# First attention of a two-layer language model: mask products on quarters of TensorE's array, values of two key tiles in one block, and three memsets on another engine

## The chip, the cores and the metric

The kernel runs on one core of a Trainium2 chip. The metric is the device time of one launch in microseconds (us); lower is better. The times of before are the median, lowest and highest of three runs.

## The reference

A forward pass of two layers over 8 x 512 tokens of width 256: token embedding of low rank, causal attention with 16 heads of 16 and rotary positions, a feed-forward with 8 experts behind a router, then a second, windowed attention and a second mixture of experts. The change is in the first attention:

```python
Q = _apply_rope(Q, cos, sin)
K = _apply_rope(K, cos, sin)
scores = jnp.einsum('bhsd,bhtd->bhst', Q, K) / jnp.sqrt(jnp.float32(D_K))
causal = jnp.tril(jnp.ones((S, S), dtype=bool))
scores = jnp.where(causal[None, None], scores, -jnp.inf)
attn = jax.nn.softmax(scores, axis=-1)
out = jnp.einsum('bhst,bhtd->bhsd', attn, V)
```

## The kernel before

The program is a row of blocks: `front` (embedding, queries, keys, values), the first attention `attend_pairs`, the first feed-forward, the projections of the second layer, the second attention, and the second feed-forward. Semaphores are counted up and waited for; the order on each engine is the order of the code.

**Units.** `attend_pairs` walks over 32 units, each of four heads of one batch (`HG = 4`). The four heads stand as two pairs: `g` picks the half of the 128 rows of TensorE's array, `tile_position=(64 * g, 0)`, so that two products run at once on 64x128 tiles, and `q` picks the plane of the buffers. A unit has six intervals, n = 0 to 5.

**Two rounds of scores.** In round A (`query_scores`, L1442) the queries of tile i are against all keys up to it, 128 to 512 columns; DVE takes the maximum of each row (`maxima`, L1562). The maxima are turned on PE (`turn_top`, L1482), split into two terms on DVE (`top_rows`), written to memory by SyncE and read back into two more rows of the unit's query buffer, against which the key buffer holds rows of -1. In round B (`key_scores`, L1462), three units later, the keys of tile j are against all queries from it on, with the maxima subtracted by these rows; ACT takes the exponential (`exps`, L1530), which lands in `prob`, transposed as the values need it.

**Masks.** The tile on the diagonal gets -1e30 above the diagonal by products of its own, in bf16, that add to the scores (L1458 in round A, L1478 in round B). `half[r, part, :]`, 64 rows by 128, is the identity shifted by 64 columns for `part` 1 and zero elsewhere; `later` and `sooner` hold the masks as 64 rows by 128 columns for each `part`. So each score product of a pair is followed by two mask products, one per `part`, on the same half of the rows, four in all with both halves.

```python
for part in range(2):
    for g in range(2):
        r = slice(64 * g, 64 * g + 64)
        mm = pe.matmul(psS[:, bank, g, col + cols - P:col + cols], half[r, part, :], later[r, part, :],
                       start=False, stop=True, tile_position=(64 * g, 0), skip_group_check=True)
```

**Values.** `values(w, j)` (L1500) multiplies the values of key tile j (17 columns, padded to 32) with the exponentials of its four heads at once, each head at its own 32 columns of the array: `tile_position=(0, VW * h)`, tiles of 128x32. The operands are plain f32, so the trace has two instructions for each. `turn_out` (L1489) transposes the sums back, and DVE divides (`normalise`).

**Banks.** Scores of both rounds go through a ring of three pairs of PSUM banks, `psS` (`RING = 3`). A group of scores waits until the group three places before it has been read, by DVE in round A and by ACT in round B (`bank_free`).

**Order on PE.** Step u has the intervals of unit u in round A and of unit u - 3 in round B in turn. Values of key tiles 0 and 1 of unit u - 3 come at n = 4 and 5, those of tiles 2 and 3 of unit u - 4 at n = 0 and 1; the turn of the maxima stands at n = 1, that of the output at n = 3.

**Buffers of keys.** Six units are kept (`Pairs`, `LOADED = 6`). Each buffer is filled with -1 once, before its first load, by `dve_minus_rows` (L169): the first three (`EARLY`) in `front`, the other three at the start of steps 1, 2 and 3 in the attention, ahead of the maxima of that step (L1596). SyncE waits for the memset before it starts a unit's eight loads (`sp_scores_in`, L172), and stands in order: maxima of unit u - 1 out, loads of unit u + 2, maxima back.

**Beside it.** POOL brings the weights of the last feed-forward in, splits them into two terms (`split`, L2023 to L2044) and writes them out, one piece for each unit; piece u waits for the maxima of unit u - 1 (L1401).

Of the kernel before, what the change touches and what calls it, by code (L numbers as in the profile page):

```python
# [17 lines left out]
P = 128  # L18
F32 = mybir.dt.float32
# [136 lines left out]
class Pairs:  # L156


    LOADED, EARLY, QROWS = 6, 3, 48
# [6 lines left out]
        self.s_out = [k.sem(f"out{n}") for n in range(2)]  # L166
        self.s_minus = k.sem("minus")

    def dve_minus_rows(self, dve, at):  # L169
        dve.memset(self.ka[:, at].bitcast(F32), -1.0).then_inc(self.s_minus, 1)  # L170

    def sp_scores_in(self, sp, u):  # L172
        b, hg = divmod(u, NHG)
# [13 lines left out]
def front(nc, a, res, ident, marks, s_got, pairs, va):  # L187
# [10 lines left out]
    with ExitStack() as ctx:  # L198
# [18 lines left out]
        part, s_out = pairs.part, pairs.s_out  # L217
# [264 lines left out]
        def _(dve):  # L482
# [39 lines left out]
                                  part[:, b % 2, :, 0, tok].bitcast(F32), ALU.subtract).then_inc(s["l"], 1)  # L522

            for at in range(pairs.EARLY):
                pairs.dve_minus_rows(dve, at)
            dve.wait_ge(s["w2"], 48)
            dve.bn_stats(w_stats[0:R3, :], w2s[0:R3, :]).then_inc(s["w2c"], 1)
            dve.wait_ge(s["w2c"], 1)
# [840 lines left out]
def attend_pairs(nc, pairs, m_dram, ident, marks, va, split):  # L1369
# [4 lines left out]
    NU = B * NHG  # L1374
    RING, AHEAD = 3, 2
# [6 lines left out]
    with ExitStack() as ctx:  # L1382
# [13 lines left out]
        @block.gpsimd  # L1396
        def _(pool):
            piece, n_pieces = split
            for u in range(n_pieces):
                if u >= 1:  # L1400
                    pool.wait_ge(s["max"], 6 * u)  # L1401
                piece(pool, u)
# [31 lines left out]
        def _(pe):  # L1434
# [7 lines left out]
            def query_scores(u, n):  # L1442
                bank = bank_free("A", u, n)
                if n == 0:
                    pe.wait_ge(s_load[u % LOADED], 16 * 8 * (u // LOADED + 1))
                i = (0, 1, 2, 2, 3, 3)[n]
                cols = P * (i + 1)
                for q in (range(2) if n < 2 else (n % 2,)):
                    col = 256 * q if n < 2 else 0
                    for g in range(2):  # L1450
                        r = slice(64 * g, 64 * g + QROWS)
                        pe.matmul(psS[:, bank, g, col:col + cols], qa[r, u % LOADED, q, P * i:P * (i + 1)],  # L1452
                                  ka[r, u % LOADED, q, 0:cols], start=True, stop=True, tile_position=(64 * g, 0),
                                  skip_group_check=True)
                    for part in range(2):
                        for g in range(2):
                            r = slice(64 * g, 64 * g + 64)
                            mm = pe.matmul(psS[:, bank, g, col + cols - P:col + cols], half[r, part, :], later[r, part, :],  # L1458
                                           start=False, stop=True, tile_position=(64 * g, 0), skip_group_check=True)
                mm.then_inc(s["scoresA"], 1)  # L1460

            def key_scores(v, n):  # L1462
                bank = bank_free("B", v, n)
                if n == 0:
                    pe.wait_ge(s_m_in[v % 2], 32 * (v // 2 + 1))
                j = (0, 0, 1, 1, 2, 3)[n]
                cols = S - P * j
                for q in (range(2) if n >= 4 else (n % 2,)):
                    col = 256 * q if n >= 4 else 0
                    for g in range(2):  # L1470
                        r = slice(64 * g, 64 * g + QROWS + MROWS)
                        pe.matmul(psS[:, bank, g, col:col + cols], ka[r, v % LOADED, q, P * j:P * (j + 1)],  # L1472
                                  qa[r, v % LOADED, q, P * j:S], start=True, stop=True, tile_position=(64 * g, 0),
                                  skip_group_check=True)
                    for part in range(2):
                        for g in range(2):
                            r = slice(64 * g, 64 * g + 64)
                            mm = pe.matmul(psS[:, bank, g, col:col + P], half[r, part, :], sooner[r, part, :],  # L1478
                                           start=False, stop=True, tile_position=(64 * g, 0), skip_group_check=True)
                mm.then_inc(s["scoresB"], 1)  # L1480

            def turn_top(v):  # L1482
# [30 lines left out]
            for u in range(NU + 4):  # L1513
                for n in range(6):
                    if u < NU:
                        query_scores(u, n)
                    if 0 <= u - 3 < NU:
                        key_scores(u - 3, n)
                    if n == 1 and 0 <= u - 1 < NU:
                        turn_top(u - 1)  # L1520
                    if n >= 4 and 0 <= u - 3 < NU:
                        values(u - 3, n - 4)
                    if n <= 1 and 0 <= u - 4 < NU:
                        values(u - 4, n + 2)
                    if n == 3 and 0 <= u - 4 < NU:
                        turn_out(u - 4)

# [33 lines left out]
        def _(dve):  # L1561
# [30 lines left out]
                                  rec[:, w % 2].unsqueeze(3).to_broadcast([P, TG, HG, DK]), ALU.mult).then_inc(s["norm"], 1)  # L1592

            for u in range(NU + 4):
                if pairs.EARLY <= u + AHEAD < LOADED:
                    pairs.dve_minus_rows(dve, u + AHEAD)  # L1596
                for n in range(6):
                    if u < NU:
                        maxima(u, n)
                    if n == 1 and 0 <= u - 1 < NU:  # L1600
                        top_rows(u - 1)
                    if n == 3 and 0 <= u - 4 < NU:
                        normalise(u - 4)
# [1398 lines left out]
```

## Time and profile before

| what | value |
|---|---|
| median of three runs | 1602.35 us (1602.24 to 1608.82) |
| profiled execution | 1604.96 us, span 1603.2 us, mean clock 0.9 |
| busy in the span | PE 1296.3 us (81%), DVE 856.1 (53%), ACT 663.0 (41%), POOL 630.6 (39%) |
| first attention, first and last score group | 119.9 us, 464.5 us |
| mask products, round A (L1458) and round B (L1478) | 1024 and 1024, 77.5 and 73.4 us busy |
| maxima on DVE (L1574) | 192, 196.0 us busy |

The span is from the first to the last instruction; the execution's own time is 1.8 us longer. PE's busy time is the union of its products. Products overlap, and their ends are modelled, so what a product costs is read from the starts of successive groups in the timeline. A row of the timeline joins successive instructions of one line on one engine. The forms read rows x columns of the weights, then partitions x elements of the moving operand: `64*128 64x128 bf16` is a product with 64 rows and 128 columns of the array in use that moves 128 columns. Products on bf16 or on f32 as the scores use it take a cycle a column, the two instructions of a plain f32 product two each.

### The profile page before, as it was taken

How to read it: one execution, taken by the hardware profiler on the slowest of the kernel's cores; microseconds unless marked ns; L12 is line 12 of the kernel's file. 1: busy time of each engine (PE TensorE's matmuls, PEld its weight loads, DVE VectorE, ACT ScalarE, POOL GpSimd, SP SyncE). 2: the span in 40 equal slices, each digit the busy share in tenths (PEclk: the TensorE clock that was granted, in tenths of full speed). 3: DMA queues.
4: the chain of work that ended last, by engine and by line, in shares of the span. 5: the costliest groups of instructions: out<-in, count | busy, mean ns of one | idle time of the engine just before them, and what ended most of it. 6: DMA issues, size and time to landing. Idle time of an engine off the chain costs nothing. (4 is left out here: it accounts for less than half of the span.)

```text
span 1603.2 us, 31400 instructions
## 1 busy us (share of the span) xinstructions
PE 1296.3 (81%) x10719; PEld 1006.9 (63%) x10720; DVE 856.1 (53%) x1797; ACT 663.0 (41%) x1260; POOL 630.6 (39%) x569
## 2 busy tenths in 40 slices
PE   6878999999978959827996666128996999989997
PEld 3655555555547747725775456118995788878886
DVE  4987677767627849975553554103432333333332
ACT  3872555555555544412443433003332333333332
POOL 6856655554022205774000001770002454544553
PEclk9995999999989977867998788658997999999998
DMA  1678877776200025545443110000017534365331
GB/s 50 197 256 267 249 234 235 233 230 201 52 15 1 1 75 171 181 123 115 112 93 105 40 53 8 7 1 26 26 40 264 128 52 123 56 196 130 50 55 22
DMA packets 122872, 179.38 MB, mean 112 GB/s; under 512 B 26052, under 2 KB 83820, under 8 KB 122772
## 3 DMA queue, kind: packets, MB, share of 16 engines
q1 hardware_dynamic: 94212, 117.15, 24.2%
q0 software_dynamic: 28560, 60.91, 14.4%
q8 instruction: 61, 1.00, 0.3%
q14 instruction: 39, 0.32, 0.1%
HBM read 104.73 MB, written 74.31 MB: 112 GB/s over the span
## 5 line engine op out<-in xcount | busy, mean ns | idle before, releaser
L1574 DVE TENSOR_REDUCE att_top<-att_psS 128x4 f32<-128x512 f32 (+2 forms) x192 | 196.0, 1036 | 83.1 <-PE att_psS L1458 83.1
L2725 POOL DMA_INDIRECT out<-ffn1c_y,ffn1c_table x72 | 113.9, 1582 | 180.5 <-ACT ffn1c_y L2838 106.2
L2714 POOL DMA_INDIRECT ffn1c_rows<-normed_rows,ffn1c_table x72 | 71.0, 986 | 151.6 <-DVE ffn1c_gate L2886 127.9
L2866 DVE TENSOR_TENSOR ffn1c_hid<-ffn1c_psG,ffn1c_sil 128x512 f32<-128x512 f32 x72 | 49.8, 692 | 145.5 <-PE ffn1c_psG L2766 145.5
L1545 ACT ACTIVATE att_prob<-att_psS 128x1024 f32<-128x1024 f32 (+1 forms) x96 | 84.6, 883 | 94.6 <-PE att_psS L1478 94.4
L1452 PE MATMUL att_psS<-pairs_ka,pairs_qa 48*128 48x384 f32 (+3 forms) x512 | 107.6, 430 | 8.3 <-PEq L198 4.0
L1545 ACT ACTIVATE pairs_part<-att_psS 128x1024 f32<-128x1024 f32 (+1 forms) x96 | 84.5, 883 | 67.0 <-PE att_psS L1478 66.7
L1472 PE MATMUL att_psS<-pairs_qa,pairs_ka 50*128 50x256 f32 (+3 forms) x512 | 99.8, 402 | 12.0 <-DVE att_top L1574 12.0
L2766 PE MATMUL ffn1c_psG<-ffn1c_w_h,ffn1c_xh 128*128 x288 | 97.8, 421 | 11.9 <-DMA ffn1c_w_l<-experts_lo 6.1
L1452 PEld LDWEIGHTS att_psS<-pairs_ka,pairs_qa 48*128 48x128 f32 x512 | 52.3, 200 | 72.9 <-issue 47.5
L2602 DVE TENSOR_TENSOR ffn1b_act_f<-ffn1b_psG,ffn1b_sil 128x256 f32<-128x256 f32 x64 | 27.2, 425 | 125.4 <-remote 67.2
L2545 PE MATMUL ffn1b_psG<-ffn1s_xh,ffn1s_w_h 128*128 (+1 forms) x256 | 55.7, 301 | 45.4 <-issue 40.0
L2766 PE MATMUL ffn1c_psG<-ffn1c_w_l,ffn1c_xh 128*128 x288 | 90.7, 397 | 0.0
L2766 PE MATMUL ffn1c_psG<-ffn1c_w_h,ffn1c_xl 128*128 x288 | 90.6, 396 | 0.0
L2374 POOL DMA_INDIRECT slots<-ffn1b_entry,ffn1b_sloti x64 | 62.1, 971 | 46.4 <-DVE ffn1b_sloti L2442 27.2
L2830 ACT CAST ffn1c_hh<-ffn1c_psH 128x512 fp32r<-128x512 f32 x72 | 42.3, 587 | 86.2 <-PE ffn1c_psH L2777 86.2
L1458 PE MATMUL att_psS<-m_later,m_half 64*128 64x128 bf16 x1024 | 77.5, 235 | 0.0
L2823 ACT ACTIVATE ffn1c_sil<-ffn1c_psG 128x512 f32<-128x512 f32 x72 | 43.1, 598 | 75.1 <-PE ffn1c_psG L2766 75.1
L2857 DVE TENSOR_TENSOR ffn1c_xl<-ffn1c_psX,ffn1c_xh 128x256 fp32r<-128x256 f32 x72 | 30.6, 425 | 81.4 <-ACT ffn1c_xh L2816 80.4
L1478 PE MATMUL att_psS<-m_sooner,m_half 64*128 64x128 bf16 x1024 | 73.4, 225 | 0.0
L1324 DVE TENSOR_REDUCE att_top<-att_psA 128x2 f32<-128x768 f32 (+3 forms) x64 | 51.3, 813 | 41.4 <-PE att_psA L1207 40.5
L1294 ACT ACTIVATE att_prob<-att_psB 128x384 f32<-128x384 f32 (+4 forms) x112 | 48.9, 471 | 57.8 <-PE att_psB L1221 57.3
(413 smaller groups left out, 3614.1 us busy)
## 6 DMA issues: line engine op xcount, KB each, us to landing
prep_raw<-in_w_all POOLq DMA_DIRECT2D x27, 512.0 KB, 4.7
experts_hi<-prep_hi POOLq DMA_DIRECT2D x27, 512.0 KB, 3.8
experts_lo<-prep_lo POOLq DMA_DIRECT2D x27, 512.0 KB, 6.1
ffn1c_w_h<-experts_hi SPq DMA_DIRECT2D x8, 1536.0 KB
ffn1c_w_l<-experts_lo SPq DMA_DIRECT2D x8, 1536.0 KB
qkv_near<-near_keys SPq DMA_DIRECT2D x32, 320.0 KB, 4.3
q_parts<-pairs_part SPq DMA_DIRECT2D x8, 1024.0 KB
k_parts<-pairs_part SPq DMA_DIRECT2D x16, 512.0 KB
```

The source lines that it names most:

```text
L1324: dve.tensor_reduce(dst, src, AX.X, ALU.max).then_inc(s["max"], 1)
L1452: pe.matmul(psS[:, bank, g, col:col + cols], qa[r, u % LOADED, q, P * i:P * (i + 1)], ka[r, u % LOADED, q, 0:cols], start=True, stop=True, ...
L1458: mm = pe.matmul(psS[:, bank, g, col + cols - P:col + cols], half[r, part, :], later[r, part, :], start=False, stop=True, tile_position=(6 ...
L1472: pe.matmul(psS[:, bank, g, col:col + cols], ka[r, v % LOADED, q, P * j:P * (j + 1)], qa[r, v % LOADED, q, P * j:S], start=True, stop=True ...
L1478: mm = pe.matmul(psS[:, bank, g, col:col + P], half[r, part, :], sooner[r, part, :], start=False, stop=True, tile_position=(64 * g, 0), sk ...
L1545: act.activation(dst, src, ACT.Exp, scale=0.25).then_inc(s["exp"], 1)
L1574: dve.tensor_reduce(dst, src, AX.X, ALU.max).then_inc(s["max"], 1)
L2374: pool.indirect_dma_start(out=self.dram["table"], in_=self.entry[:, t, n, :], in_offset=None, out_offset=bass.IndirectOffsetOnAxis(ap=self ...
L2545: mm = pe.matmul(psG[:, hb % 2, g, 0:TT], w[:, g, c, cols], x[:, c, bass.ds(i * TT, TT)], start=(q == 0), stop=(q == 5))
L2714: pool.indirect_dma_start(out=rows[:, t.buf, :], out_offset=None, in_=dram["rows"], in_offset=bass.IndirectOffsetOnAxis(ap=table[:, t.valu ...
L2725: pool.indirect_dma_start(out=rows_out, in_=y[:, t.buf, :], in_offset=None, out_offset=bass.IndirectOffsetOnAxis(ap=table[:, t.value:t.val ...
L2766: mm = pe.matmul(psG[:, t.par, g, :], x[:, t.par, P * c:P * (c + 1)], w[:, bass.ds(at, 1), col:col + F1], start=(q == 0), stop=(q == 5))
```

## The change

Three things change in the first attention.

- Each mask product uses only the 64 output partitions on which its `part` of `half` is not zero: weights of 64x64 at `tile_position=(64 * g, 64 * part)`. Of the columns it takes those that the mask can reach: in round A all 128 for part 0 and the last 64 for part 1, in round B the first 64 for part 0 and all 128 for part 1.
- The values of key tiles 0 and 1 both come at n = 5, those of tiles 2 and 3 both at n = 1.
- The last three key buffers are filled with -1 by POOL, at the start of its part of the attention, ahead of its first fetch.

```diff
-    def dve_minus_rows(self, dve, at):
-        dve.memset(self.ka[:, at].bitcast(F32), -1.0).then_inc(self.s_minus, 1)
+    def minus_rows(self, eng, at):
+        eng.memset(self.ka[:, at].bitcast(F32), -1.0).then_inc(self.s_minus, 1)
...
         @block.gpsimd
         def _(pool):
             piece, n_pieces = split
+            for at in range(pairs.EARLY, LOADED):
+                pairs.minus_rows(pool, at)
             for u in range(n_pieces):
...
                             r = slice(64 * g, 64 * g + 64)
-                            mm = pe.matmul(psS[:, bank, g, col + cols - P:col + cols], half[r, part, :], later[r, part, :],
-                                           start=False, stop=True, tile_position=(64 * g, 0), skip_group_check=True)
+                            m = slice(64 * part, 64 * part + 64)
+                            mm = pe.matmul(psS[m, bank, g, col + cols - P + 64 * part:col + cols], half[r, part, m],
+                                           later[r, part, 64 * part:], start=False, stop=True,
+                                           tile_position=(64 * g, 64 * part), skip_group_check=True)
...
-                            mm = pe.matmul(psS[:, bank, g, col:col + P], half[r, part, :], sooner[r, part, :],
-                                           start=False, stop=True, tile_position=(64 * g, 0), skip_group_check=True)
+                            m = slice(64 * part, 64 * part + 64)
+                            mm = pe.matmul(psS[m, bank, g, col:col + 64 + 64 * part], half[r, part, m],
+                                           sooner[r, part, 0:64 + 64 * part], start=False, stop=True,
+                                           tile_position=(64 * g, 64 * part), skip_group_check=True)
...
-                    if n >= 4 and 0 <= u - 3 < NU:
-                        values(u - 3, n - 4)
-                    if n <= 1 and 0 <= u - 4 < NU:
-                        values(u - 4, n + 2)
+                    if n == 5 and 0 <= u - 3 < NU:
+                        values(u - 3, 0)
+                        values(u - 3, 1)
+                    if n == 1 and 0 <= u - 4 < NU:
+                        values(u - 4, 2)
+                        values(u - 4, 3)
...
             for u in range(NU + 4):
-                if pairs.EARLY <= u + AHEAD < LOADED:
-                    pairs.dve_minus_rows(dve, u + AHEAD)
                 for n in range(6):
```

On PE, the end of a steady unit before, from its last interval but one. The first size of an output is its partitions; L1452 and L1472 are scores of the two rounds, L1458 and L1478 their masks, L1507 values, one row for each key tile:

```order
L1472 MATMUL att_psS<-pairs_qa,pairs_ka 128x256 x2
L1478 MATMUL att_psS<-m_sooner,m_half 128x128 x4
L1507 MATMUL att_psO<-pairs_part,values 32x512 x4
L1452 MATMUL att_psS<-pairs_ka,pairs_qa 128x512 x2
L1458 MATMUL att_psS<-m_later,m_half 128x128 x4
L1472 MATMUL att_psS<-pairs_qa,pairs_ka 128x128 x2
L1478 MATMUL att_psS<-m_sooner,m_half 128x128 x4
L1472 MATMUL att_psS<-pairs_qa,pairs_ka 128x128 x2
L1478 MATMUL att_psS<-m_sooner,m_half 128x128 x4
L1507 MATMUL att_psO<-pairs_part,values 32x384 x4
L1452 MATMUL att_psS<-pairs_ka,pairs_qa 128x128 x2
```

The same place with the change (L1454 and L1476 scores, L1461 and L1483 masks, L1513 values):

```order
L1476 MATMUL att_psS<-pairs_qa,pairs_ka 128x128 x2
L1483 MATMUL att_psS<-m_sooner,m_half 64x64 x2
L1483 MATMUL att_psS<-m_sooner,m_half 64x128 x2
L1513 MATMUL att_psO<-att_prob,values 32x512 x4
L1513 MATMUL att_psO<-att_prob,values 32x384 x4
L1454 MATMUL att_psS<-pairs_ka,pairs_qa 128x128 x2
L1461 MATMUL att_psS<-m_later,m_half 64x128 x2
L1461 MATMUL att_psS<-m_later,m_half 64x64 x2
L1454 MATMUL att_psS<-pairs_ka,pairs_qa 128x128 x2
```

The four products of a mask group are now two on 64 partitions with 64 columns and two with 128, and both blocks of values stand behind the last interval.

On DVE, the start of the attention before (L1574 maxima, L170 the memset, L1580 and L1582 the rows of maxima):

```order
L1574 TENSOR_REDUCE att_top<-att_psS 128x4 x2
L1574 TENSOR_REDUCE att_top<-att_psS 128x2 x4
L170 MEMSET pairs_ka 128x1024
L1574 TENSOR_REDUCE att_top<-att_psS 128x4 x2
L1580 CAST att_topT<-att_psM 16x128
L1582 TENSOR_TENSOR att_topT<-att_psM,att_topT 16x128
L1574 TENSOR_REDUCE att_top<-att_psS 128x2 x4
```

On POOL with the change, from the start of its part of the attention (L2029 fetches, L2045 and L2047 split):

```order
L1396 UNCONDITIONAL_BRANCH
L170 MEMSET pairs_ka 128x1024 x3
L2034 MEMSET prep_one 128x1
L2029 DMA prep_raw<-in_w_all 128x1024 x2
L2045 TENSOR_TENSOR prep_hi<-prep_raw,prep_one 128x1024
L2047 TENSOR_TENSOR prep_lo<-prep_raw,prep_hi 128x1024
```

The three memsets have left DVE, where they stood ahead of the maxima of three steps, and stand in a row ahead of POOL's first fetch.

## Rows read from the trace of the kernel before

**Rows 1.** Stretches of the first attention: ramp, rise of the clock, one steady unit
```profile
core 0: us, PE busy (x) PEld busy (x) DVE busy (x) ACT busy (x) POOL busy (x), PEclk, DMA share, GB/s
127.50:135.00 7.50, 6.77 (x56) 3.83 (x50) 7.19 (x10) 0.00 (x0) 7.04 (x7) 0.50 0.55 168
...
142.00:155.00 13.00, 12.27 (x105) 7.68 (x105) 6.94 (x9) 4.69 (x5) 10.54 (x8) 0.51 0.96 298
300.30:310.60 10.30, 9.87 (x141) 5.79 (x135) 7.24 (x10) 5.74 (x7) 5.92 (x5) 1.00 0.76 246
```

**Rows 2.** Timeline of PE, one steady unit: start us, us to the last end, what
```profile
302.58 0.29 PE L1478 MATMUL att_psS<-m_sooner,m_half 64*128 64x128 bf16 x4
302.79 0.28 PE L1486 MATMUL att_psM<-m_ident,att_top 128*16 128x128 f32 x1
303.00 0.45 PE L1507 MATMUL att_psO<-att_prob,values 128*32 128x128 f32 x8
303.39 0.44 PE L1452 MATMUL att_psS<-pairs_ka,pairs_qa 48*128 48x384 f32 x2
...
305.13 0.44 PE L1472 MATMUL att_psS<-pairs_qa,pairs_ka 50*128 50x384 f32 x2 [0.43 <-DVE att_top L1574]
...
307.17 0.29 PE L1478 MATMUL att_psS<-m_sooner,m_half 64*128 64x128 bf16 x4
307.39 1.09 PE L1507 MATMUL att_psO<-pairs_part,values 128*32 128x512 f32 x8
308.41 0.50 PE L1452 MATMUL att_psS<-pairs_ka,pairs_qa 48*128 48x512 f32 x2
...
308.85 0.31 PE L1472 MATMUL att_psS<-pairs_qa,pairs_ka 50*128 50x128 f32 x2
309.00 0.29 PE L1478 MATMUL att_psS<-m_sooner,m_half 64*128 64x128 bf16 x4
309.10 0.31 PE L1472 MATMUL att_psS<-pairs_qa,pairs_ka 50*128 50x128 f32 x2
...
310.27 0.33 PE L1452 MATMUL att_psS<-pairs_ka,pairs_qa 48*128 48x128 f32 x2
310.44 0.29 PE L1458 MATMUL att_psS<-m_later,m_half 64*128 64x128 bf16 x4
310.54 0.31 PE L1452 MATMUL att_psS<-pairs_ka,pairs_qa 48*128 48x128 f32 x2
```

**Rows 3.** Timeline of DVE in the same unit
```profile
302.49 1.23 DVE L1574 TENSOR_REDUCE att_top<-att_psS 128x4 f32<-128x1024 f32 x1 [1.00 <-PE att_psS L1458]
...
304.14 1.80 DVE L1574 TENSOR_REDUCE att_top<-att_psS 128x2 f32<-128x768 f32 x2
306.33 0.26 DVE L1589 RECIPROCAL att_rec<-att_psM 128x16 f32<-128x16 f32 x1 [0.39 <-PE att_psM L1495]
...
307.06 1.20 DVE L1574 TENSOR_REDUCE att_top<-att_psS 128x2 f32<-128x1024 f32 x1
```

**Rows 4.** Timeline of PE: transposes of the second attention; router products of the first feed-forward
```profile
753.30 0.49 PE L1271 MATMUL att_psM<-m_ident,att_outT 96*128 96x96 f32 x4
753.63 0.23 PE L1220 MATMUL att_psB<-bands_mask_k,bands_idb 128*128 128x144 bf16 x1
...
509.58 0.62 PE L1708 MATMUL ffn0a_psH<-ffn_xh,ffn0a_ws_lo 128*128 128x512 f32 x2
510.04 0.62 PE L1708 MATMUL ffn0a_psR<-ffn_xh,ffn0a_wr_hi 128*8 128x512 f32 x2
510.50 0.62 PE L1708 MATMUL ffn0a_psR<-ffn_xl,ffn0a_wr_hi 128*8 128x512 f32 x2
```

**Rows 5.** Memset on DVE (timeline), memset on POOL (its line), POOL's fetch (timeline)
```profile
127.62 0.91 DVE L170 MEMSET pairs_ka<- 128x1024 f32 x1 [0.16 <-issue]
...
L272 POOL MEMSET values<- x1: 519/519/519, 1.8 to 1.8; 128x512 f32 x1
...
310.61 0.54 POOL L2023 DMA_DIRECT2D prep_raw<-in_w_all  x1 [3.98 <-DVE att_top L1574]
```

More of the change, by code:

```diff
@@ L524, in _ @@
             for at in range(pairs.EARLY):
-                pairs.dve_minus_rows(dve, at)
+                pairs.minus_rows(dve, at)
             dve.wait_ge(s["w2"], 48)
```

## The prediction

> **What bounds the kernel now.** I read the profile's page for where each stage lies, then the stretches of the first attention, then one unit of it on TensorE and on VectorE. The stretches [rows 1] show two parts. Up to about 142 us only query scores exist: DVE is busy 7.19 us of 7.50 in one stretch of it and PE waits for it, at the lower clock (0.50, 1.2 GHz). From 155 us on the clock is granted in full (2.4 GHz) and PE is busy 9.87 us of 10.30, with DVE at 7.24, ACT at 5.74 and POOL at 5.92. So PE sets the pace, and a unit (four heads of one batch) takes 10.3 us.
>
> Inside a unit [rows 2] I read starts, not durations, because products overlap: what a group costs is the time from its start to the next group's. Two score products with 128 columns take 0.15 us to the masks, and the four mask products 0.10 to the next scores. There are 16 such pairs of groups in a unit (8 of query scores, 8 of key scores). The same four mask products take 0.22 when the values come next and 0.21 when the turn of the maxima comes next: products on halves of the array's rows are then followed by products that use all rows, and the next group starts some 0.12 later. Two more places show such a step. The turn of the maxima is one product of 128 columns; four transposes in a row cost 0.33 for 96 columns each [rows 4], 0.083 apiece, so 0.11 for 128, yet the values after it start 0.21 later [rows 2]. Both use all 128 rows; only the values stand at four column positions, and they start 0.10 late. Going back costs too: values on 128 columns need 4 x 128 cycles, 0.21 us, and take 0.39; on 512 columns 0.85, and take 1.02. I read the excess of 0.17 as 0.10 to run out and some 0.07 for weights that were not loaded under other work.
>
> **The masks, into quarters.** Per group the change removes nothing from the count (four products, four weight loads), lets the four run at once, and cuts two of them to 64 columns. It saves one round of 128 columns, 0.05 us. But scores stay on 64x128 tiles and masks now stand on 64x64 tiles, so every pair of groups changes the shape of the tiles twice. The trace of before has no step from 64x128 to 64x64. From below the price is nothing: the narrow router products (8 of 128 columns of the array) follow full-width ones at 0.46 us, like their neighbours [rows 4], so a narrow product as such is free; but they use one position only. From above it is the 0.12 of rows 2. The nearest row is the turn of the maxima before the values, where the rows in use stay the same and column positions appear: 0.10. I take 0.10 for each change.
>
> What these rows show has a name in the Trainium skill, page "TensorEngine Tiling (Array Packing)", section Tiling Modes: it lists 64x128 and 64x64 as different configurations and says "Changing tiling mode (not just tile) drains the TensorE". The trace agrees at the steps named above (0.10 to 0.12), and no row shows this one. By the rule the sum is the one below, without it rival 1. The same page's Restrictions say that column tiling switches the fast load of weights off, which would put the mask's loads nearer the upper end of my bounds; no row here shows a 64-column load.
>
> Per steady unit:
> - scores to masks: run out once more, 16 x 0.10 = +1.60.
> - masks to the next group: now 0.10 us. Then 0.05 for one round, 0.10 to run out, 0.06 for weights (that of the values, 0.07, rounded down for the shorter element): 0.21. Five groups a unit already pay 0.21 to 0.22 (three stand before values, one before the turn of the maxima, one before the turn of the output). The other 11 x 0.11 = +1.21.
> - scores behind a change take 0.17 to their masks (310.27 to 310.44) instead of 0.15 [rows 2]: 16 instead of 5 of them, +0.22.
>
> **Values of two key tiles together.** Two of four blocks of values stand behind another block instead of behind masks. Their masks pay a change anyway, so only the block's own run-out goes, 0.10 for a weight load of about 0.05: 2 x -0.05 = -0.10. The exponentials that they need were done an interval earlier, so no new wait comes with them. What the merge moves: between the maxima of two key intervals PE now has less of its own work, and DVE has none less. DVE works from 302.49 to 308.3 almost without a break [rows 3], and PE already waits 0.43 for it once [rows 2]. With PE slower by 3 us a unit this wait goes under: -0.43. With PE faster it would grow, which is the first rival's case.
>
> **The rows of -1.** DVE drops three memsets of 0.91 us, two of them in the stretch that DVE bounds, each ahead of the maxima that the transfer of the next unit waits for. POOL takes them on: 128x512 takes 0.519 there, so 128x1024 about 1.0, 3.1 us in all before its first fetch. POOL waits 3.98 us in each unit for DVE before the next piece [rows 5], and its pieces end before the stage does, so nothing shows of it. On SP the loads of the fourth unit come behind the first rows of maxima, as before, and PE's wait for them is a transfer's in a stretch with the DMA queues full (0.96 [rows 1]). The gain lies between 0 and 2.7 (three times 0.91); I take 1, since the transfers there stay full.
>
> **Sum.** 1.60 + 1.21 + 0.22 - 0.10 - 0.43 = +2.50 us per unit, 10.3 to 12.8. All 32 units have key scores after 142 us and 29 have query scores there, so 30.5 units: +76. With -1 at the front, +75 on the profiled execution's 1604.96: 1680. The median of the three runs is 2.6 below that execution, so **1677 us**. Bounds: weights wholly hidden, 16 x -0.06 x 30.5 = -29, 1648; 0.12 per change (27 added) and 0.10 for weights, +36, 1713.
>
> **Rivals.**
> 1. Quarters need no run-out (faster). For: the rows in use stay 64, and the router products changed width for nothing [rows 4]. Against: turn of the maxima to values, 0.10 with the same rows. It decides if the step costs under about 0.03. PE would save 16 x 0.05 and 2 x 0.17 of the merged values, 1.15 us a unit. But DVE's chain from the maxima of the second interval to those of the fifth is 5.4 us of work [rows 3], and PE's own work beside it, 5.8 now (302.58 to 308.85 less the wait [rows 2]), shrinks to about 5, so a good part comes back as waits: -0.4 to -0.9 a unit, 1573 to 1590, **1583**. If the quarters' weights are also uncovered (0.06 x 16), nothing is left: about 1602.
> 2. Half the price: the way in costs 0.10 and the way back is covered by the next scores' weight load, which is uncovered today too. 1.21 shrinks to near 0: +1.25 a unit, **1638**.
> 3. The clock comes late. It stood at 0.50 through the ramp, though PE was busy 6.77 of 7.5 us in one stretch, and rose by 155 us, when values had joined the scores [rows 1]. In the changed kernel the products stand further apart, and no row tells whether it rises at the same point. A unit at 1.2 GHz costs some 7 us more (columns, 5.6 us, and uncovered weights, 1.6, take twice as long); ten of them give **1750**.
> 4. The order built from the change does show quarters, merged values and POOL's memsets, so the case that nothing changes is left out.
>
> **How the numbers follow.** My forecast has 0.69: three steps in the trace cost 0.10 to 0.12, with rows changed or not. Rival 1 has 0.17 as a gain and 0.04 where the weights eat it, rival 2 0.06, rival 3 0.04. Half a per cent, 8 us, is about what can be told from no change here. Faster by more than that 0.17, within it 0.04, slower 0.79. The range takes the forecast's bounds (nearly all of 0.69), rival 2 and the no-gain case: 1600 to 1715.
>
> **What would show it.** In the changed kernel's trace: a unit of 12.8 us instead of 10.3, 0.25 from 128-column scores to masks instead of 0.15, and 0.21 from masks to scores instead of 0.10; PE's wait for the maxima gone; DVE's share of the stage near 0.57; other stages as before. I am wrong if the masks follow the scores at 0.15 still, or if the gap is right and the unit is not: then something else hid it. If the clock is 0.50 after 160 us, rival 3 holds. If the ramp is shorter by more than 3 us, I undervalued the memsets.

## The result and the profile after

The changed kernel takes 1799.33 us (median of 10 runs, 1780.06 to 1805.81), the kernel before on the same chip 1604.68 (10 runs, 1599.45 to 1680.33): a ratio of 1.119, with a 95% interval of 1.114 to 1.124. The forecast of 1677 had the direction right and the size wrong by 122 us, and the range of 1600 to 1715 doesn't hold the result. A few executions of before (1680, 1805 and 1809 us) and of e3_memsets (1794 and 1798) took longer, the last four at a mean clock of 0.77, in a stretch that no kept trace shows; the ratios, and the median of e3_memsets below, leave them out.

From the profiled execution after (1802.37 us, span 1800.6, mean clock 0.795), the page's busy times and the rows of its 40 slices of 45 us that show PE and the clock:

```profile
PE 1516.4 (84%) x10719; PEld 1076.9 (60%) x10720; DVE 863.1 (48%) x1794; ACT 667.0 (37%) x1260; POOL 634.7 (35%) x572
...
PE   6879999999999988779549967562599699999997
...
PEclk9975566566565589977769977685699799999999
```

PE's busy time grew by 220 us, that of DVE, ACT and POOL by 7 at most. From the fourth slice to the fourteenth PE is at 9, yet its clock at 5 or 6. That is the first attention: its first scores and its last masks start at 117.6 and 655.1 us, 537.5 apart, against 344.8 before (119.9 to 464.7). These 192.7 us are nearly all of the 197.4 by which the span grew; what follows the stage takes 1145.5 us, against 1138.5.

Stretches of the first attention after, to be read against [rows 1]. The third to the seventh row cut one steady unit into five; the eighth is the whole unit, the last most of the stage:

```profile
core 0: us, PE busy (x) PEld busy (x) DVE busy (x) ACT busy (x) POOL busy (x), PEclk, DMA share, GB/s
127.50:135.00 7.50, 7.50 (x57) 3.81 (x55) 6.99 (x10) 0.00 (x0) 7.02 (x7) 0.50 0.72 234
142.00:155.00 13.00, 13.00 (x93) 6.27 (x97) 6.85 (x8) 5.29 (x6) 10.34 (x9) 0.50 0.97 287
300.30:303.40 3.10, 3.10 (x22) 1.67 (x20) 1.65 (x3) 1.23 (x2) 0.00 (x0) 0.50 0.86 192
303.40:306.80 3.40, 3.40 (x30) 1.83 (x30) 2.02 (x3) 1.02 (x1) 0.00 (x0) 0.50 0.25 43
306.80:310.30 3.50, 3.50 (x22) 0.93 (x22) 0.59 (x1) 0.60 (x1) 2.51 (x3) 0.51 0.39 125
310.30:313.70 3.40, 3.40 (x45) 1.90 (x41) 1.40 (x2) 1.14 (x2) 3.10 (x3) 1.00 0.06 25
313.70:317.10 3.40, 3.40 (x31) 1.66 (x30) 1.94 (x4) 1.63 (x3) 0.30 (x1) 0.50 0.89 315
300.30:317.30 17.00, 17.00 (x135) 8.03 (x133) 7.60 (x10) 5.82 (x8) 5.92 (x5) 0.60 0.49 141
190.00:600.00 410.00, 410.00 (x3200) 193.19 (x3192) 182.43 (x240) 141.23 (x168) 121.95 (x103) 0.60 0.44 128
```

A unit takes 17.07 us instead of 10.3, and the clock explains most of it. Before, it stood at 1.00 without a break from 155 us to the end of the stage. Now it first rises at 156.7 us, hardly later than before, and is 1.00 for 3.4 us of each unit and 0.50 for the rest, unit after unit, always at the same place. PE shows no idle time at all, so nothing in the columns of busy time tells this; PEclk does.

PE's timeline over that place, after (L1454 and L1476 scores, L1461 and L1483 masks, L1513 values), against [rows 2]:

```profile
306.04 0.48 PE L1476 MATMUL att_psS<-pairs_qa,pairs_ka 50*128 50x128 f32 x2
306.44 0.32 PE L1483 MATMUL att_psS<-m_sooner,m_half 64*64 64x64 bf16 x4
306.70 0.47 PE L1476 MATMUL att_psS<-pairs_qa,pairs_ka 50*128 50x128 f32 x2
...
307.35 3.13 PE L1513 MATMUL att_psO<-pairs_part,values 128*32 128x512 f32 x16
310.41 0.33 PE L1454 MATMUL att_psS<-pairs_ka,pairs_qa 48*128 48x128 f32 x2
310.67 0.24 PE L1461 MATMUL att_psS<-m_later,m_half 64*64 64x128 bf16 x4
310.85 0.33 PE L1454 MATMUL att_psS<-pairs_ka,pairs_qa 48*128 48x128 f32 x2
...
315.12 0.69 PE L1454 MATMUL att_psS<-pairs_ka,pairs_qa 48*128 48x384 f32 x2
315.74 0.32 PE L1461 MATMUL att_psS<-m_later,m_half 64*64 64x128 bf16 x4
```

At full clock (310.41) the scores with 128 columns take 0.26 to the masks, and the masks 0.18 to the next scores; I had forecast 0.25 and 0.21. At half clock the same two steps take 0.40 and 0.26 (306.04 to 306.44 to 306.70). The clock rises at 310.3, at the end of 3 us of value products, and falls 3.4 us later, after a run of scores and masks in turn.

Who waits, in the whole kernel after:

```profile
DVE att_top L1582 <- PE att_psS L1461: 247.4, 150, 4.4
...
ACT att_prob L1553 <- PE att_psS L1483: 180.0, 92, 24.1
ACT pairs_part L1553 <- PE att_psS L1483: 152.9, 88, 4.0
```

All three wait for PE's masks. The order of work isn't in question; PE itself is slow.

### The profile page after: what moved, and what is told of

Its sections match the earlier page's. It is cut to its first block and busy times, and to the rows that moved or that the text cites. A ratio compares the mean times of both kernels' runs of the same rounds, so it can differ in the third digit from the quotient of the medians.

```text
span 1800.6 us, 31400 instructions
## 1 busy us (share of the span) xinstructions
PE 1516.4 (84%) x10719; PEld 1076.9 (60%) x10720; DVE 863.1 (48%) x1794; ACT 667.0 (37%) x1260; POOL 634.7 (35%) x572
## 5 line engine op out<-in xcount | busy, mean ns | idle before, releaser
L1582 DVE TENSOR_REDUCE att_top<-att_psS 128x4 f32<-128x512 f32 (+2 forms) x192 | 200.1, 1047 | 250.3 <-PE att_psS L1461 247.4
L1454 PE MATMUL att_psS<-pairs_ka,pairs_qa 48*128 48x384 f32 (+3 forms) x512 | 143.2, 556 | 6.9 <-PEq L198 4.0
L1476 PE MATMUL att_psS<-pairs_qa,pairs_ka 50*128 50x256 f32 (+3 forms) x512 | 140.6, 546 | 0.0
L1454 PEld LDWEIGHTS att_psS<-pairs_ka,pairs_qa 48*128 48x128 f32 x512 | 62.3, 240 | 74.8 <-issue 50.7
L2029 POOL DMA_DIRECT2D prep_raw<-in_w_all x27 | 14.8, 547 | 233.8 <-DVE att_top L1582 224.6
L1476 PEld LDWEIGHTS att_psS<-pairs_qa,pairs_ka 50*128 50x128 f32 x512 | 65.7, 252 | 27.6 <-issue 2.8
L1483 PE MATMUL att_psS<-m_sooner,m_half 64*64 64x64 bf16 (+1 forms) x1024 | 76.9, 267 | 0.0
L1461 PE MATMUL att_psS<-m_later,m_half 64*64 64x128 bf16 (+1 forms) x1024 | 72.6, 259 | 0.0
L1513 PE MATMUL att_psO<-att_prob,values 128*32 128x128 f32 (+3 forms) x512 | 71.6, 707 | 0.0
L1513 PE MATMUL att_psO<-pairs_part,values 128*32 128x128 f32 (+3 forms) x512 | 71.6, 707 | 0.0
```

The lines of the kernel that those rows point to most:

```text
L1461: mm = pe.matmul(psS[m, bank, g, col + cols - P + 64 * part:col + cols], half[r, part, m], later[r, part, 64 * part:], start=False, stop=True,
L1483: mm = pe.matmul(psS[m, bank, g, col:col + 64 + 64 * part], half[r, part, m], sooner[r, part, 0:64 + 64 * part], start=False, stop=True, t ...
L1513: mm = pe.matmul(psO[VW * h:VW * h + VW, P * j:S], flat[:, first:first + VW * H:H], prob[w % 2][:, h, START[j]:START[j] + S - P * j], star ...
L1582: dve.tensor_reduce(dst, src, AX.X, ALU.max).then_inc(s["max"], 1)
```

## Experiments

Three theories of the clock. A run-out is the time by which the next group starts later when the shape of the tiles changes. **A**: the run-outs between shapes space the products out, so that the array has too little to do in each stretch, and the clock goes down for that. **B**: the merged values are at fault, since they leave long stretches with nothing but scores and masks. **C**: products on quarters or the change of shape as such bring the clock down, however much work stands around them. Each kernel is compared with the kernel before on its own chip.

### The parts apart

e1_quarters is before with the masks on quarters, e2_values before with the merged values, e3_memsets before with the three memsets on POOL, e4_rest the last two together.

> Only the mask products on quarters; values and memsets as before. Theory A (the quarters' shape changes thin out the products, and that alone takes the clock down): the mean clock in 200 to 550 us is 0.50 to 0.60 and the time is at least that of the whole change, 1790 to 1950 us, the upper end if the merged values were what brought the clock back for a moment in each unit. Theory B (the clock falls only because the merged values leave the rest of the unit thin): the clock stays at 1.00, a unit takes 12.6 to 12.9 us, and the time is about 1680 us.

> Only the values merged. Theory A: the clock stays at 1.00, two run-outs a unit go, and PE's wait for the maxima grows: 1596 to 1606 us. Theory B (the merge is what costs the clock): mean clock below 0.9 in 200 to 400 us, over 1650 us.

> Only the three memsets on POOL. All theories: the stage starts and ends 0 to 2.7 us earlier against its own start, the rest is unchanged: 1600 to 1604 us, no clear difference.

> The whole change without the quarters: merged values and the memsets on POOL. Theory A: within 0.5% of before, 1595 to 1605 us, all of the change's loss gone. Theory B: most of the loss stays, over 1650 us.

| kernel | median us | ratio to before (95%) | unit us | clock in the stage |
|---|---|---|---|---|
| e1_quarters | 1881.24 | 1.170 (1.167 to 1.173) | 19.3 | 0.50 throughout |
| e2_values | 1604.97 | 0.998 (0.997 to 1.000) | 10.27 | 1.00 |
| e3_memsets | 1603.68 | 0.998 (0.996 to 0.999) | 10.29 | 1.00 |
| e4_rest | 1603.28 | 0.9985 (0.997 to 1.000) | 10.27 | 1.00 |

Most of the stage in e1_quarters:

```profile
200.00:600.00 400.00, 400.00 (x2761) 175.56 (x2765) 160.41 (x209) 120.24 (x146) 122.09 (x103) 0.50 0.40 125
```

The quarters alone cost more than the whole change. So B has it the wrong way round: merged, the values are the one dense place that lifts the clock for 3.4 us a unit, and with the quarters in they are worth 82 us (1881 against 1799, the memsets included), while without the quarters they are worth between nothing and 5 us (the interval of e2_values). The trace tells why. A line of PE's waits over 200 to 400 us, with the total in us, the times and the longest, of before:

```profile
PEld att_psS L1472 <- DVE att_top L1574: 12.1, 20, 0.6
```

and of e2_values:

```profile
PEld att_psS L1472 <- DVE att_top L1576: 22.7, 40, 0.6
```

PE waits for the maxima twice a unit instead of once; what the merge saves comes back as a wait.

### Work between the run-outs

e5_twice_before issues each score product twice in before, e6_twice_after in after (the same numbers are written again). e8_allrows puts before's masks on all 128 rows, four in a row instead of two by two, which adds each mask twice:

```diff
-                    for g in range(2):
+                    for g in (0, 1, 0, 1):
```

```diff
-  half[r, part, :], later[r, part, :], start=False, stop=True, tile_position=(64 * g, 0), ...
+  half[:, part, :], later[:, part, :], start=False, stop=True, ...
```

> The kernel before with each score product issued twice (the second overwrites the first with the same numbers). Gives the price of the doubling at full clock: weights 0.12 and the columns again, 16 x 0.12 + 2.1 = 4 us a unit less some of PE's wait, so 1710 to 1730 us, clock 1.00.

> The whole change with each score product issued twice. Theory A: the columns added keep the clock up; at 1.00 the unit takes the 12.3 to 12.8 us that the switches give plus 4 us, 16.3 to 16.8, so 1790 to 1810 us, no longer than the whole change, which does less; and 60 to 80 us more than the kernel before with doubled scores. Theory C: the clock stays at 0.5 to 0.65 and the time goes over 1950 us.

> The kernel before with its four mask products on all 128 rows, one after the other, each adding the mask of both halves (the mask is added twice, which leaves the result as it is). It keeps two changes of tile shape per score group, but streams 4 rounds of 128 columns instead of 2. Theory A (the clock falls because columns stand too far apart, whatever the tiles): the clock stays at 1.00, a unit takes 14 to 15.5 us, 1720 to 1760 us, below the whole change although each group of masks takes longer. Theory C (the change of shape itself, or its run-outs, bring the clock down): the clock is 0.50 to 0.65 and the time over 1850 us.

e5_twice_before took 1675.7 us (ratio 1.041, 1.038 to 1.045), with units of 12.4 us at clock 1.00. I had expected 1710 to 1730. The second issue cost some 2.7 us a unit (2.1 and the wait of 0.6 that went under), while the expectation had 4. e6_twice_after took 1833.76 and 1874.66 us in its two executions; it missed its range too, for the clock came back in part only. The trace is of the longer one:

```profile
200.00:300.00 100.00, 100.00 (x703) 51.62 (x704) 32.43 (x44) 25.70 (x31) 23.64 (x20) 0.50 0.34 103
300.00:450.00 150.00, 150.00 (x1372) 81.10 (x1372) 64.28 (x85) 48.89 (x58) 47.40 (x40) 0.74 0.45 130
...
316.00:330.00 14.00, 14.00 (x169) 8.07 (x165) 7.44 (x10) 5.73 (x8) 5.26 (x4) 1.00 0.47 137
360.00:420.00 60.00, 60.00 (x419) 31.39 (x418) 20.41 (x28) 15.83 (x19) 12.36 (x11) 0.50 0.40 112
```

The same unit takes 23.7 us at 0.50 and 14.15 at 1.00, and the stage goes back and forth between the two, under the same instructions.

e8_allrows took 1728.59 and 1757.73 us, both in the range of A (1720 to 1760) and far from that of C (over 1850); the trace is of the longer one. It too changes shape at each pair of groups, 16 times a unit on the way in and 16 on the way out:

```profile
300.16 0.40 PE L1458 MATMUL att_psS<-m_later,m_half 128*128 128x128 bf16 x4
300.48 0.44 PE L1472 MATMUL att_psS<-pairs_qa,pairs_ka 50*128 50x384 f32 x2
```

Four masks in a row take 0.32 us to the next scores. The transposes of [rows 4] give 0.11 for 128 columns in f32; a bf16 product takes half of that, 0.22 for four, and the 0.10 over it is the run-out. Its stretches:

```profile
160.00:230.00 70.00, 70.00 (x397) 35.02 (x395) 22.24 (x28) 17.06 (x22) 17.71 (x15) 0.50 0.39 114
240.00:600.00 360.00, 360.00 (x3390) 200.75 (x3392) 187.81 (x254) 149.10 (x181) 115.59 (x98) 1.00 0.51 139
```

Here the clock rose late, at 235 us, and then held to the end of the stage at units of 14.15 us (A had 14 to 15.5), over as many changes of shape as in the changed kernel. That speaks against C as far as it lays the clock on changes of shape as such. The clock is at 0.50 for some 80 us longer than in before and then at 1.00 for 380, with the same work in each unit: both levels can last.

### Fewer changes of shape

e7_roundA is the whole change with quarters in round A only (8 mask groups of 16). e9_grouped is the whole change with the scores of both rounds first in each interval and their masks behind them in one group, 6 groups a unit:

```diff
+                    if u < NU:
+                        query_masks(u, n)
+                    if 0 <= u - 3 < NU:
+                        key_masks(u - 3, n)
```

e9_grouped doesn't keep the reference's output, so only its time is used: where two planes share a bank (n below 2 in round A, from 4 on in round B), the scores of the second now stand between the scores and the masks of the first. The products and their sizes are unchanged.

> Whole change, but quarters in round A only: 16 of the 32 changes of shape a unit go. Theory A: columns stand closer than in the whole change; if the clock holds at 1.00 a unit takes about 11.2 us and the time is 1630 to 1645 us. If it falls in part, 1660 to 1720 us. Theory C would have the clock below 0.8 all the same.

> The whole change, but in each interval the scores of both rounds come first and the quarters of both after them: 6 pairs of changes of shape a unit instead of 16. Read from the half-converted kernel, a pair costs 0.17 to 0.19 us at full clock, so a unit takes 12.1 - 10 x 0.17 = 10.4 us at 1.00, plus new waits, since scores are released later: 1605 to 1630 us. Theory A (columns too far apart take the clock down): the clock stays at 1.00 and nearly the whole loss goes, with the same quarters. Theory C (a product on quarters itself brings the clock down, however seldom the shape changes): clock below 0.8, over 1680 us.

e7_roundA took 1631.73 us (ratio 1.014, 1.009 to 1.019), units of 11.0 us, clock 1.00:

```profile
300.00:311.00 11.00, 10.63 (x141) 6.16 (x137) 7.27 (x11) 5.88 (x8) 5.93 (x6) 1.00 0.79 218
```

C expected a clock below 0.8, so a unit with 8 groups on quarters doesn't bear it out. This is the unit of the changed kernel at full clock, half way: 0.7 us more than before for half of the groups. PE's timeline in it shows the two kinds side by side:

```profile
300.42 0.44 PE L1454 MATMUL att_psS<-pairs_ka,pairs_qa 48*128 48x384 f32 x2
300.80 0.24 PE L1461 MATMUL att_psS<-m_later,m_half 64*64 64x128 bf16 x4
300.97 0.44 PE L1476 MATMUL att_psS<-pairs_qa,pairs_ka 50*128 50x384 f32 x2
301.26 0.29 PE L1482 MATMUL att_psS<-m_sooner,m_half 64*128 64x128 bf16 x4
```

Scores to quarters 0.38, quarters to scores 0.17; scores to halves 0.29.

e9_grouped took 1705.21 us (ratio 1.062, 1.060 to 1.065), units of 13.8 us. Its clock goes up and down, 0.79 on the mean, and now PE also has gaps:

```profile
200.00:400.00 200.00, 176.01 (x1961) 87.27 (x1965) 110.84 (x149) 86.41 (x105) 84.82 (x73) 0.79 0.63 177
```

With six changes in and six out instead of 16, the run-outs are few, but PE stands idle for 24 us of 200 waiting for the maxima (three times a unit, up to 0.82 us at a time), while the clock goes between 1.00 and 0.50. A expected full clock and 1605 to 1630 us, and C a clock below 0.8 and over 1680 us; the result is C's, but the idle time that the new order brought in would lower the clock by A too. The run doesn't decide between them.

### What a change of shape is

e10_onepos takes the column position out: the first mask pair of a group on 64x64 tiles at position (64g, 0), the second on 64x128 tiles as before.

```diff
+                            m = slice(0, 64 if part == 0 else P)
...
-   psS[:, bank, ...], half[r, part, :], ...
+   psS[m, bank, ...], half[r, part, m], ...
```

> The kernel before with the first pair of mask products on 64 columns at the same position as the scores, (64 g, 0), and the second pair on 128 columns as before. No product stands at column position 64. If a change of tile shape costs its run-out whatever the position: scores to masks 0.25 us for 128 columns, and one more run-out between the two pairs, clock down and over 1800 us. If only products at another column position cost: scores to masks 0.15 us as before, 1600 to 1610 us.

It took 1921.25 us (ratio 1.196, 1.193 to 1.199), units of 20.7 us, clock 0.50. PE's timeline in it:

```profile
304.53 0.45 PE L1473 MATMUL att_psS<-pairs_qa,pairs_ka 50*128 50x128 f32 x2
304.91 0.54 PE L1480 MATMUL att_psS<-m_sooner,m_half 64*64 64x128 bf16 x4
```

and in before's ramp, at the same clock:

```profile
132.48 0.47 PE L1452 MATMUL att_psS<-pairs_ka,pairs_qa 48*128 48x128 f32 x2
132.76 0.43 PE L1458 MATMUL att_psS<-m_later,m_half 64*128 64x128 bf16 x4
```

The scores with 128 columns take 0.38 us to the masks instead of 0.28 (0.25 to 0.28 over the ramp), and inside the mask group, by the single records that the row joins, the 64x128 pair starts 0.25 behind the 64x64 pair instead of 0.12. So the price is for going between 64x128 and 64x64, at one column position as at two.

### One dense stretch

Was the clock only never raised, or is it taken down? In e11_kick (e1_quarters), e12_kick_after (the whole change) and e13_kick_before (before) the score products of one interval of one unit are issued 24 times over:

```diff
-                    for g in range(2):
+                    for g in (0, 1) * (24 if (u, n) == (4, 5) else 1):
```

> Quarters alone, and once, in the sixth step of the fifth unit of the first attention, the score products are issued 24 times over, so that PE has some 10 us of nothing but products of one shape (the same numbers are written again). Quarters alone ran at a granted clock of 0.50 through all of the first attention. If the clock only lacked one dense stretch to rise, and would then hold in the quarters' rhythm, it stands at 1.00 after this stretch to the end of the first attention, the units after it take 12 to 12.5 us and the whole 1670 to 1700 us. If the quarters' rhythm itself lets the clock fall, it rises in or behind this stretch and is back at 0.50 within about a unit: the units stay at 19.3 us and the whole at 1870 to 1895 us.

> The whole change with the same one dense stretch. In the whole change the clock rises once per unit behind the merged value products and falls some 3.4 us later. If the rhythm of the quarters lets it fall, the stretch changes nothing after it: units of 17.1 us, 1795 to 1815 us. If one longer dense stretch is what was missing, the clock holds after it, units of 12.5 to 12.8 us, 1665 to 1690 us.

> The kernel before with the same dense stretch, for its price: 23 times two score products of 128 columns more at full clock, at most 0.1 us each, less what lay under other work: 2 to 6 us over the kernel before, clock 1.00.

e11_kick took 1861.39 and 1889.64 us, e12_kick_after 1800.61 (ratio 1.120, 1.103 to 1.138), e13_kick_before 1614.72 (1.004, 1.001 to 1.008), so the block itself costs 1 to 12 us; in the trace of e13_kick_before the unit with the block takes 15.5 us instead of 10.3, so 5.2. Stretches of e11_kick; the dense block runs from 178.4 to 186.8 us:

```profile
156.00:178.40 22.40, 22.40 (x155) 9.25 (x153) 8.72 (x11) 6.81 (x8) 9.62 (x9) 0.50 0.72 211
...
187.70:199.70 12.00, 12.00 (x139) 6.20 (x137) 7.44 (x11) 5.77 (x7) 5.92 (x5) 1.00 0.52 179
199.70:218.40 18.70, 18.70 (x218) 9.62 (x216) 11.26 (x16) 9.16 (x12) 11.30 (x10) 1.00 0.58 172
218.40:240.00 21.60, 21.60 (x151) 9.85 (x149) 8.88 (x13) 7.13 (x9) 6.46 (x6) 0.50 0.59 188
240.00:700.00 460.00, 460.00 (x3168) 200.98 (x3168) 181.63 (x238) 138.87 (x168) 106.00 (x89) 0.50 0.32 100
```

The dense block raises the clock at 184 us. It holds for 34 us, of which 31 are two and a half units of the same rhythm behind the block, longer than the one unit that I had written down, and falls back at 218.5; from there it stays at 0.50 to 706 us, when only key scores are left. The execution traced is the one of 1861 us. So the clock isn't only slow to rise: the rhythm of the quarters takes it down. In e12_kick_after it falls at 204 us and the rise and fall of every unit goes on as without the block.

The 34 us are worth more than that: they hold the quarters' unit at full clock, which no other run of the quarters alone has. The same group in two successive units, in e11_kick:

```profile
198.39 0.49 PE L1452 MATMUL att_psS<-pairs_ka,pairs_qa 48*128 48x512 f32 x2
...
210.37 0.50 PE L1452 MATMUL att_psS<-pairs_ka,pairs_qa 48*128 48x512 f32 x2
```

and in e12_kick_after:

```profile
187.87 1.75 PE L1513 MATMUL att_psO<-pairs_part,values 128*32 128x512 f32 x16
...
199.52 1.74 PE L1513 MATMUL att_psO<-att_prob,values 128*32 128x512 f32 x16
```

11.98 us with the quarters alone, 11.65 with the whole change. I had forecast 12.8.

### A version that beats both

c3_late is before with only the values of key tiles 2 and 3 together at n = 1. c7_turn2 adds the memsets on POOL and the turn of the output at n = 2 instead of 3.

```diff
-                    if n <= 1 and 0 <= u - 4 < NU:
-                        values(u - 4, n + 2)
+                    if n == 1 and 0 <= u - 4 < NU:
+                        values(u - 4, 2)
+                        values(u - 4, 3)
```

> The kernel before with the values of key tiles 2 and 3 together at n = 1, those of 0 and 1 apart at n = 4 and 5 as before. One run-out less a unit, and no block of values taken from between the maxima, where DVE's chain sets the pace: if that chain is what ate the merge's gain, 1590 to 1597 us, and both merges together (measured at 0.998) stay behind. If not, 1600 to 1605 us.

> The same with the memsets on POOL and the turn of the output at n = 2 instead of 3, ahead of DVE's division: 1587 to 1596 us if DVE's chain is the bound there; not better than the one before if the turn's place does not matter.

c3_late took 1595.99 us (ratio 0.993, 0.991 to 0.995), with units of 9.92 us; c7_turn2 1595.29 (0.993, 0.991 to 0.995), units of 9.86. PE's wait for the maxima in c3_late, over 200 to 400 us, is

```profile
PEld att_psS L1472 <- DVE att_top L1575: 10.7, 21, 0.5
```

once a unit, as in before: the values of tiles 0 and 1 left apart stand between two key intervals and cover DVE there. One merged block gains 0.37 us a unit, and the second merge of the change gives it back. The other two edits of c7_turn2 add nothing that can be told.

## Why the prediction was wrong

**Bound.** Right: PE sets the pace, before and after. DVE's share of the stage is 0.44 after (182.43 of 410 us) and not the 0.57 that I had written, since the units are so long.

**Scores to masks**, forecast 16 x 0.10 and 0.22 for scores behind a change, 1.82 us a unit. Right but for some 0.2: with 128 columns 0.26 us at full clock instead of 0.15, and over the 16 steps of e11_kick's unit 1.60 more than before. The Trainium skill says on the page "TensorEngine Tiling (Array Packing)", section Tiling Modes, that a change of tiling mode drains TensorE. The trace agrees between 64x128 and 64x64 (0.11 at full clock), and e10_onepos does so without a change of column position (0.11 and 0.13, at half clock). Rival 1, which lived on the router products [rows 4], falls.

**Masks to the next group**, forecast 0.21. Oversized: 0.17 to 0.18 at full clock, before scores, before values and before the turn of the maxima. The 0.06 for weights that I carried over from the values was some 0.02 to 0.03. So 11 groups pay 0.08 each and not 0.11, and the five that paid 0.21 to 0.22 already gained 0.04 each, which I had left at nothing: +0.7 instead of +1.21.

**PE's wait**, forecast -0.43 absorbed. Right that it goes; by starts it was 0.6 a unit and not 0.43. In before's timeline the masks ahead of the wait are

```profile
304.42 0.29 PE L1458 MATMUL att_psS<-m_later,m_half 64*128 64x128 bf16 x4
```

and the scores come at 305.13 [rows 2], 0.71 later, where 0.10 is usual. I took the idle time in the brackets, which counts from the modelled end of the masks.

**Merged values**, forecast -0.10. At full clock and with the quarters in, -0.33 (11.98 to 11.65): the second block loses the whole excess of 0.17 that I had read off [rows 2], not only 0.05 of it, which is how rival 1 had priced it. Without the quarters it comes back as a wait (e2_values).

**Rows of -1**, forecast -1 with bounds of 0 and -2.7. e3_memsets gives -1 to -7 us, too close to nothing to size it. The ramp, from the first query scores to the first key scores, is 23.7 us long in before and 22.8 in e2_values, with the memsets on DVE, and 21.1 in e3_memsets and 22.1 in e4_rest, with them on POOL: 0.7 to 2.6 us less. In the changed kernel it is 24.3, since the quarters are in it too. The three memsets take 2.73 us on POOL there, where I had 3.1.

**Sum at full clock.** Forecast +2.50 us a unit, measured +1.36 (11.65 less 10.29). With 30.5 units that is 41 us instead of 76, and a kernel of some 1645 us. Had the clock held, the forecast would have been high by 30 us, and rival 2's number (1638) the nearest, though by luck: rival 2 had the way back cost nothing, and it costs 0.08, while the wait and the merged values gave more than I had put in. (Its own terms add up to +1.29 a unit and 1640, not to +1.25 and 1638.) e7_roundA, with half the quarters, is at 1632, in line.

**The clock.** This is the step that failed: the sum was written at a clock that the changed kernel didn't keep. I counted every unit from about 142 us on at 1.00, since before has that level from 155 us to the end of the stage. The forecast names the way it could fail ("if the clock is 0.50 after 160 us, rival 3 holds"), but rival 3 had the clock come late, for ten units, with 0.04. It doesn't come late (156.7 us): it doesn't stay. 3.4 us at full clock and the remaining 8.2 us of the 11.65 stretched to 13.7 make the 17.07 that I measure, so 5.4 us of each unit's 6.8 are the clock, some 150 us of the stage's 193; the full-clock price is the other 41. I gave it a small chance though I had written that no row tells whether the clock rises at the same point. Rival 3's price of a unit at half clock, some 7 us, was right (19.31 against 11.98); the number of units was not. The row that should have carried more weight was the ramp [rows 1]: PE busy 6.77 of 7.5 us by its records, and still at 0.50. There PE was busy by the records and yet at half clock, and the change puts run-outs into every stretch of a stage that runs at full clock. A change that makes a unit 13% longer at full clock can so cost it the step between two levels.

**What is shown and what isn't.** Shown: the clock falls in the quarters' rhythm (e11_kick), with no part of the values or memsets (e1_quarters); half the quarters leave it at 1.00 (e7_roundA); a dense block lifts it for a while (e11_kick, and the merged values in every unit of the changed kernel); as many changes of shape with more columns between them can hold it (e8_allrows). This fits A, but doesn't prove it. Open: whether quarter products weigh less with whatever sets the clock, beside being spaced out; e6_twice_after, which has whole scores twice and quarters, holds it only at times (14.15 us a unit at 1.00, 23.7 at 0.50), and e9_grouped mixes run-outs with idle time. Why e8_allrows rises at 235 us and not before isn't known either; its two executions lie 29 us apart, so the point may move, and one execution of each kernel with a trace can't tell how often it does. The executions of the changed kernel lie 26 us apart too.

The Trainium skill has, on the page "TensorE: Matmul & The Clock Gate", section Part 1: The HAM clock gate, that "the default state is throttled, and activity releases the throttle". The dense blocks agree (0.50 before them, 1.00 from 184 us on, within the block, and from 310.3 on, at its end). What the page calls activity isn't the busy time of the records: PE is busy 400 of 400 us in e1_quarters and stays at 0.50.

## What to carry to other kernels

Before products on TensorE are cut into smaller tiles, count the changes of shape: here each pair of groups paid 0.11 us at full clock on the way in and 0.08 on the way out, what the smaller masks save already taken off. Then ask what the clock does, since a full PE row at PEclk 0.5 was here the sign of a stage that had lost it; read PEclk in every stretch before any busy time, and price a loss of the clock over the whole stage, not over a few units. When blocks are merged, look which wait they covered: one merge gained 0.7%, the second one gave it back.

## What the hardware showed that I had not expected

- PE records 100% busy and 0.50 granted for 460 us in a row (e11_kick, 240 to 700 us), while the same kernel ran two and a half units at 1.00 shortly before. Both levels carry on for a time under the same instructions; in e6_twice_after they take turns, at 14.15 and 23.7 us a unit.
- The clock can lock to a kernel's own period: 3.4 us at 1.00 and 13.7 at 0.50 in every unit of the changed kernel.
- Half clock costs 1.61 in time, not 2, on a stage of small products: 19.31 against 11.98 us for the same unit.
- The narrow products at position (0, 0) of the router [rows 4] don't run out, and 64x64 products at (64g, 0) among 64x128 ones do (e10_onepos).
- The run-out hardly grows at half clock: 0.11 us from scores to masks at full clock (e11_kick, and 310.41 to 310.67 after), 0.11 to 0.15 at half (e10_onepos, and 306.04 to 306.44 after against 0.25 to 0.28 in before's ramp).
